# Paired expert buffers, a split last weight transfer and routing transfers on another queue in a one-core vision-transformer layer

### What is the reference?

```python
logits = jnp.einsum('bsd,ed->bse', x, gate_w) + gate_b
probs = jax.nn.softmax(logits, axis=-2)
vals_t, idx_t = jax.lax.top_k(probs.transpose(0, 2, 1), K)        # 8 tokens for each expert
...
merged = jnp.einsum('bked,bke->bed', tok, vals)                   # one row for each image and expert
h = jnp.einsum('bei,eih->beh', jnp.concatenate([merged, ones], -1), w1)   # w1: 32 x 257 x 1024
h = jax.nn.gelu(h, approximate=False)
o = jnp.einsum('bej,ejo->beo', jnp.concatenate([h, ones], -1), w2)        # w2: 32 x 1025 x 256
out_tok = jnp.einsum('beo,bke->bkeo', o, vals).reshape(b, K * E, d)
out = jnp.zeros_like(x).at[jnp.arange(b)[:, None], flat_idx].add(out_tok)
```

### What was edited?

Groups 2 to 6 keep their four buffers, but each buffer now holds two whole experts of w1 (or w2) instead of a half of four, in runs of 8 KB. TensorE waits for both buffers of a layer before it starts on that layer, and sync refills them when both are used. The very last chunk (group 7, second half of w2) is loaded in two transfers of 1 MB with runs of 2 KB, and TensorE waits for the second behind half of the products. The bias product of group 0 moves from the place behind the attention output to the place behind the second half's logits, the dummy products around it change from 12, 4, 12 to 16, 4, 5, and the bias products use all 128 rows (`pick` grows from 128 KB to 512 KB). The small transfers of the routing weights are issued by sync instead of ScalarE.

```diff
@@ -47,6 +47,7 @@
 NCHUNK = NG * PARTS
 NBUF = 10
 EARLY = 4
+PAIRED = range(2, NG - 1)
 TABLES = 128 + 2 * E + 2 * S + 7
 XROWS = 112
 SELS = 256 + B
@@ -140,9 +141,9 @@
         last_sel = [hi_flat[:, B * S + 128 * k:B * S + 128 * (k + 1)] for k in range(2)]
         image_mask = hi_flat[:, B * S + 256:B * S + SELS]
         pm_last = ckv_dup[:, 0:2 * B * S].rearrange("p (k b s) -> p k b s", k=2, b=B)
-        bias1 = r_av[0:E, 0:HID]
-        bias2 = r_av[0:E, HID:HID + D]
-        sel_sb = r_av[0:E, HID + D:HID + D + NG * 128]
+        bias1 = r_av[:, 0:HID]
+        bias2 = r_av[:, HID:HID + D]
+        sel_sb = r_av[:, HID + D:HID + D + NG * 128]
         hg = r_p[:, 0:HID]
         hT = r_p[:, 1024:2048].rearrange("p (k n) -> p k n", k=8)
         o_sb = r_ot[:, 0:2 * D].rearrange("p (g n) -> p g n", g=2)
@@ -252,12 +254,26 @@
 
 
             def load(q):
-                e, part, k = GE * (q // PARTS), q % PARTS, q % NBUF
-                if part < 2:
-                    src = w1[e:e + GE, 0:D, :].rearrange("e (p c) h -> c p e h", c=2)[part]
+                gr, part, k = q // PARTS, q % PARTS, q % NBUF
+                e = GE * gr
+                if gr in PAIRED:
+                    e += 2 * (q % 2)
+                    dst = chunk[k].rearrange("p (e n) -> p e n", e=2)
+                    if part < 2:
+                        src = w1[e:e + 2, 0:D, :].rearrange("e (p c) h -> p e (c h)", c=2)
+                    else:
+                        src = w2[e:e + 2, 0:HID, :].rearrange("e (p k) d -> p e (k d)", k=8)
                 else:
-                    src = w2[e:e + GE, 0:HID, :].rearrange("e (p i k) d -> i p e (k d)", i=2, k=4)[part - 2]
-                sp.dma_start(chunk[k].rearrange("p (e n) -> p e n", e=GE), src).then_inc(s_buf[k], 16)
+                    dst = chunk[k].rearrange("p (e n) -> p e n", e=GE)
+                    if part < 2:
+                        src = w1[e:e + GE, 0:D, :].rearrange("e (p c) h -> c p e h", c=2)[part]
+                    else:
+                        src = w2[e:e + GE, 0:HID, :].rearrange("e (p i k) d -> i p e (k d)", i=2, k=4)[part - 2]
+                if q == NCHUNK - 1:
+                    sp.dma_start(dst[:, :, 0:2 * D], src[:, :, 0:2 * D]).then_inc(s_buf[k], 16)
+                    sp.dma_start(dst[:, :, 2 * D:4 * D], src[:, :, 2 * D:4 * D]).then_inc(s_end, 16)
+                else:
+                    sp.dma_start(dst, src).then_inc(s_buf[k], 16)
 
             for q in range(EARLY):
                 load(q)
@@ -270,14 +286,25 @@
             sp.dma_start(hi_flat[:, B * S:B * S + SELS], sel).then_inc(s_sel, 16)
 
             sp.wait_ge(s_otm, 2 * NM)
-            sp.dma_start(bias1, w1[:, D:D + 1, :].rearrange("e a h -> (e a) h")).then_inc(s_bias, 16)
-            sp.dma_start(bias2, w2[:, HID:HID + 1, :].rearrange("e a h -> (e a) h")).then_inc(s_bias, 16)
+            sp.dma_start(bias1[0:E, :], w1[:, D:D + 1, :].rearrange("e a h -> (e a) h")).then_inc(s_bias, 16)
+            sp.dma_start(bias2[0:E, :], w2[:, HID:HID + 1, :].rearrange("e a h -> (e a) h")).then_inc(s_bias, 16)
             sp.dma_start(sel_sb, pick).then_inc(s_bias, 16)
             load(NBUF - 1)
 
+            sp.wait_ge(s_pool1, 1)
+            for half in range(2):
+                sp.wait_ge(s_pm, half + 1)
+                for i in range(4):
+                    sp.dma_start(pm_e[64 * half:64 * half + E, HB * half:HB * (half + 1), :].rearrange("p (q i) s -> p i q s", i=4)[:, i, :, :],
+                                 pm_pad[half][32 * i:32 * i + 32, :, 0:S]).then_inc(s_pme, 16)
+
             for q in range(NBUF, NCHUNK):
                 gr, part = (q - NBUF) // PARTS, (q - NBUF) % PARTS
-                if part == 0:
+                if gr in PAIRED and part < 2:
+                    sp.wait_ge(s_hid, 2 * gr + 2)
+                elif gr in PAIRED:
+                    sp.wait_ge(s_o, gr + 1)
+                elif part == 0:
                     sp.wait_ge(s_w1a, gr + 1)
                 elif part == 1:
                     sp.wait_ge(s_hid, 2 * gr + 2)
@@ -564,14 +591,6 @@
                 act.activation(pmT[half][0:ROWS, :, :].rearrange("p q n -> p (q n)"), bank[(4, 7)[half]][0:ROWS, 0:256],
                                ACT.Copy).then_inc(s_pmte, 1)
 
-            def pm_by_expert(half):
-
-                act.wait_ge(s_pool1, 1)
-                act.wait_ge(s_pm, half + 1)
-                for i in range(4):
-                    act.dma_start(pm_e[64 * half:64 * half + E, HB * half:HB * (half + 1), :].rearrange("p (q i) s -> p i q s", i=4)[:, i, :, :],
-                                  pm_pad[half][32 * i:32 * i + 32, :, 0:S]).then_inc(s_pme, 16)
-
             def merged_out(half):
                 act.wait_ge(s_mg, half + 1)
                 act.activation(merged[:, 2 * half, :], bank[(4, 2)[half]][:, 0:D], ACT.Copy).then_inc(s_mge, 1)
@@ -593,7 +612,6 @@
             router_exps(0)
             heads_out(1, 6)
             pm_turned_out(0)
-            pm_by_expert(0)
             heads_out(1, 7)
             merged_out(0)
             attn_out(1)
@@ -601,7 +619,6 @@
             hn2_turned_out(1)
             router_exps(1)
             pm_turned_out(1)
-            pm_by_expert(1)
             merged_out(1)
             merged_turned_out(1)
             act.wait_ge(s_mte, 4)
@@ -952,13 +969,13 @@
             turn_merged(0)
             for t in range(4, NT):
                 turn_back(t)
-            bias(0)
-            keep_warm(12, 2)
+            keep_warm(16, 2)
             for t in range(4, NT):
                 turn_hn2(t)
             keep_warm(4, 2)
             logits(1)
-            keep_warm(12, 2)
+            bias(0)
+            keep_warm(5, 2)
             turn_pm(1)
             keep_warm(2, 2)
             merge(1)
@@ -988,6 +1005,22 @@
 
             def wait_chunk(q):
                 pe.wait_ge(s_buf[q % NBUF], 16 * (q // NBUF + 1))
+
+            def w1_part(gr, c, j, n):
+
+                if gr in PAIRED:
+                    q, at = PARTS * gr + j // 2, 2 * HID * (j % 2) + c * HID + n * 512
+                else:
+                    q, at = PARTS * gr + c, j * HID + n * 512
+                return chunk[q % NBUF][:, at:at + 512]
+
+            def w2_part(gr, k, j):
+
+                if gr in PAIRED:
+                    q, at = PARTS * gr + 2 + j // 2, 2 * HID * (j % 2) + k * D
+                else:
+                    q, at = PARTS * gr + 2 + k // 4, j * HID + (k % 4) * D
+                return chunk[q % NBUF][:, at:at + D]
 
             def group(gr):
@@ -1004,12 +1037,13 @@
                            pm_e[:, HB * half:HB * (half + 1), :].rearrange("p b s -> p (b s)"),
                            start=True, stop=True).then_inc(s_rep, 1)
                 for c in range(2):
-                    q = PARTS * gr + c
-                    wait_chunk(q)
+                    wait_chunk(PARTS * gr + c)
+                    if gr in PAIRED and c == 0:
+                        wait_chunk(PARTS * gr + 1)
                     for n in range(2):
                         for j in range(GE):
                             last = mm(bank[n][32 * j:32 * j + 32, :], mT[:, c, GE * gr + j, :],
-                                      chunk[q % NBUF][:, j * HID + n * 512:j * HID + (n + 1) * 512],
+                                      w1_part(gr, c, j, n),
                                       start=False, stop=(c == 1), skip_group_check=True)
                         if c == 1:
                             last.then_inc(s_hid, 1)
@@ -1031,14 +1065,16 @@
                     last.then_inc(s_th, 1)
                 mm(bank[3][:, 0:D], sel_sb[:, 128 * gr:128 * (gr + 1)], bias2, start=True, stop=False, skip_group_check=True)
                 for kk in range(2):
-                    q = PARTS * gr + 2 + kk
                     pe.wait_ge(s_the, 2 * gr + kk + 1)
-                    wait_chunk(q)
+                    wait_chunk(PARTS * gr + 2 + kk)
+                    if gr in PAIRED and kk == 0:
+                        wait_chunk(PARTS * gr + 3)
                     for k in range(4 * kk, 4 * kk + 4):
+                        if gr == NG - 1 and k == 6:
+                            pe.wait_ge(s_end, 16)
                         for j in range(GE):
                             last = mm(bank[3][32 * j:32 * j + 32, 0:D], hT[:, k, 32 * j:32 * j + 32],
-                                      chunk[q % NBUF][:, j * HID + (k % 4) * D:j * HID + (k % 4 + 1) * D], start=False,
-                                      stop=(k == 7), skip_group_check=True)
+                                      w2_part(gr, k, j), start=False, stop=(k == 7), skip_group_check=True)
                     last.then_inc((s_w2a, s_o)[kk], 1)
                     if kk == 0 and gr == 6:
                         for k in range(2):
@@ -1453,7 +1489,7 @@
     mask[0:NPATCH] = mask[64:64 + NPATCH] = 1.0
 
     sel = np.zeros((128, SELS), np.float32)
-    pick = np.zeros((E, NG * 128), np.float32)
```

(2 more changed lines are left out.)

### What did one profiled run look like?

The page is one execution under the profiler, slowest core; times in us unless marked ns, Lnnn a source line. Parts: engine busy times, 40 slices in busy tenths (PEclk is TensorE's granted clock), DMA queues, the critical chain, the costliest instruction groups (busy, mean ns, idle before and its releaser), DMA issues.

```text
span 315.5 us, 5767 instructions
## 1 busy us (share of the span) xinstructions
PE 272.0 (86%) x2384; PEld 165.9 (53%) x2384; DVE 144.4 (46%) x383; ACT 75.9 (24%) x148; POOL 69.7 (22%) x77
## 2 busy tenths in 40 slices
PE   0299889998999899999979789898989987689974
PEld 0298665575567566655448544445354443254442
DVE  4798988985998655066363311101010210210013
ACT  3528556113121534343120130101011010010100
POOL 4050337956899311120000020000000000000000
PEclk9999999999999979999987999989999999989999
DMA  7999970000000002999262059999999999999943
GB/s 199 386 319 404 409 284 0 2 0 3 1 2 0 2 2 58 415 385 415 83 193 113 6 171 391 392 409 385 408 386 397 397 388 409 386 411 406 410 173 116
DMA packets 20634, 76.65 MB, mean 243 GB/s; under 512 B 1824, under 2 KB 2752, under 8 KB 20352
## 3 DMA queue, kind: packets, MB, share of 16 engines
q1 hardware_dynamic: 19200, 75.81, 63.4%
q10 hardware_dynamic: 1408, 0.47, 0.6%
HBM read 74.89 MB, written 0.92 MB: 240 GB/s over the span
## 4 chain that ended last, share of the span: by engine, by line
PE 45%; DVE 20%; DMA 11%; SPq 10%; ACT 4%; ACTq 3%; issue 3%; POOL 1%; DVEq 0%; POOLq 0%
SPq L260 10%; DMA w_ring<-in_w 8%; PE bank L1039 7%; PE bank L770 6%; PE bank L1011 4%; PE bank L709 4%; PE bank L631 4%; PE bank L784 3%; PE bank L938 3%; DMA tab<-in_tables 3%; DVE w_ring L1181 3%; PE bank L761 3%; PE bank L1030 2%; ACTq L1415 2%; ACTq L572 2%
## 5 line engine op out<-in xcount | busy, mean ns | idle before, releaser
L631 PEld LDWEIGHTS bank<-tab 128*128 128x128 f32 x346 | 44.8, 209 | 13.1 <-issue 12.0
L631 PE MATMUL bank<-tab 128*128 128x128 f32 x346 | 48.3, 297 | 2.3 <-DVE small L1112 1.6
L1392 DVE COPY r_p<-bank 128x512 f32<-128x512 f32 x16 | 11.1, 691 | 70.4 <-PE bank L1030 70.4
L616 ACT ACTIVATE r_p<-bank 128x512 f32<-128x512 f32 x16 | 8.9, 595 | 104.4 <-PE bank L1011 104.4
L1039 PE MATMUL bank<-w_ring,r_p 128*32 128x256 f32 x480 | 29.4, 393 | 2.5 <-DMA w_ring<-in_w 2.5
L1011 PE MATMUL bank<-w_ring,r_pt 128*32 128x512 f32 x224 | 26.9, 616 | 3.0 <-DMA w_ring<-in_w 2.9
L1039 PEld LDWEIGHTS bank<-w_ring,r_p 128*32 128x32 f32 x480 | 15.1, 113 | 15.8 <-issue 7.5
L1181 DVE TENSOR_TENSOR w_ring<-bank,tab 128x296 f32<-128x296 f32 x48 | 20.2, 457 | 5.8 <-PE bank L709 5.5
L709 PE MATMUL bank<-w_ring 128*64 128x296 f32 x128 | 19.4, 423 | 2.3 <-ACT ckv_dup L437 1.3
L770 PE MATMUL bank<-r_ot,r_av 128*128 128x296 f32 x64 | 20.1, 439 | 0.5 <-ACT r_ot L481 0.5
L1397 DVE COPY r_ot<-bank 128x256 f32<-128x256 f32 x8 | 3.4, 424 | 37.1 <-PE bank L1039 37.1
(11 more groups left out here) (158 smaller groups left out, 382.4 us busy)
## 6 DMA issues: line engine op xcount, KB each, us to landing
w_ring<-in_w SPq DMA_DIRECT2D x29, 2048.0 KB, 24.3
r_z<-in_w SPq DMA_DIRECT2D x3, 2048.0 KB, 24.4
w_ring<-in_x SPq DMA_DIRECT2D x4, 672.0 KB, 11.0
w_ring<-in_wup SPq DMA_DIRECT2D x1, 1536.0 KB, 12.5
r_av<-in_wvo SPq DMA_DIRECT2D x1, 1536.0 KB, 19.5
out<-resid SPq DMA_DIRECT2D x4, 224.0 KB, 2.5
w_ring<-in_tokw SPq DMA_DIRECT2D x1, 768.0 KB, 9.0
r_lo<-r_ot ACTq DMA_DIRECT2D x48, 8.0 KB
```

Source lines behind the costliest of these rows:

```text
L631: mm(bank[b][:, 0:128], ident[:, :], ident[:, :], start=True, stop=True)
L1392: v.tensor_copy(hT[:, 4 * k:4 * k + 4, :].rearrange("p k n -> p (k n)"), bank[2][:, :]).then_inc(s_the, 1)
```

### How long did it take before?

| | before |
|---|---|
| time, median of 3 (lowest to highest) | 317.21 us (315.22 to 319.49) |
| profiled execution: time, span | 317.42 us, 315.5 us |
| TensorE busy, share of the span | 272.0 us, 86% |
| mean granted clock of TensorE | 0.973 |
| DMA traffic, mean rate over the span | 76.65 MB, 243 GB/s |
| DMA rate from 127 to 132 us (4 KB runs of w1) | 417 GB/s |
| DMA rate from 172 to 183 us | 6 GB/s |
| ScalarE's issues of line 572 in the chain of waits | 154.87 to 157.57 us and 177.05 to 180.04 us |
| transfer of `pick` in the chain of waits | 160.27 to 162.65 us |

### What did the forecast say?

The prediction took weight transfers to bound the kernel from about 186 us to the end. Restart about 6 us, rate 2 us and tail 1 us summed to 9 us, giving 308.5 us, range 304.0 to 313.0 us.

### Did it help?

The kernel now needs 1.0% less time.

| | before | after |
|---|---|---|
| time, median of 15 runs (lowest to highest) | 316.79 us (313.31 to 320.76) | 312.58 us (310.20 to 316.27) |
| ratio to before, 95% interval | | 0.9897 (0.9866 to 0.9928) |
| profiled execution's span | 315.5 us | 310.8 us |
| mean granted clock of TensorE | 0.973 | 0.967 |
| DMA packets of the sync queue | 19200 | 15344 |

What follows compares the result with a forecast made beforehand.

Steps and rivals of the forecast that it cites:

- TensorE is faster than the stream and only follows: From about 186 us to the end: TensorE is faster than the weight transfers at 396 GB/s, which bound the kernel.
- Waiting for both buffers of a layer costs nothing, since ten buffers stay ahead of the stream: In the paired groups: the waits for both buffers and the later refills should cost nothing.
- The restart: At group 0, for which the weight stream waits: moved bias 3.6 us, ScalarE's issues 1.5 and 1.0 us, together about 6 us.
- the issues taken from ScalarE behind the routing: After the routing: ScalarE, issuing transfers, copies merged rows at 180.08 us, VectorE its share at 178.56 us; gain 1.5 us.
- The 1.0 us counted for such issues in the first half: In the first half: four issues held ScalarE for 2.7 us while TensorE's merge ran, so 1.0 us was counted.
- The rate: Stream of 18 paired chunks: 8 KB runs halve the packets, 95 us at 396 GB/s, 90.5 at 417; 2 us counted.
- The tail: Behind the last landing: 32 matmul records take 1.97 us, half of them now run before it; gain 1 us.

### Why was the prediction wrong?

The forecast was 308.5 us, 9 us less than before; measured were 312.58 us, a ratio of 0.9897 (0.9866 to 0.9928). The main cause: TensorE, not the weight stream, sets the end of the changed kernel. Group 6 now waits for both buffers of w2 together, and a scatter of 3.6 to 4.4 us (products that add the outputs of earlier groups back to their tokens) stands behind that joint wait. It used to run between the two halves of w2 and while the second was still landing. Moving only that scatter ahead of the wait took the kernel from 311.26 to 306.54 us on one chip, from 0.9889 (0.9835 to 0.9943) to 0.9733 (0.9693 to 0.9773) of before.

- **"TensorE is faster than the stream and only follows": true before the change, but only by 0.59 us.** TensorE then waited 2.92 us for a chunk of group 6's w1, until 274.69 us, not again until 304.94 us, and then 0.59 us for the last chunk. That margin was all that could be added to TensorE's work behind its last long wait, and the prediction did not look at it. After the change TensorE reached the last 16 records about 5.0 us after their weights had landed (302.0 and 297.0 us).
- **"Waiting for both buffers of a layer costs nothing, since ten buffers stay ahead of the stream": the step that failed, and the reason given did not bear on it.** Ten buffers did keep the stream fed; it ran at 403 to 414 GB/s through the joint waits. But the price is paid by TensorE. The landing that starts its last unbroken work was a chunk of w1 at 274.6 us before and the second buffer of w2, two chunks further on, at 276.1 us after. Behind it stand 34.7 us (276.1 to 310.8) instead of 40.9 us (274.6 to 315.5). The difference, 6.2 us less work minus 1.5 us later, is the 4.7 us by which the spans of the two profiled executions differ. With group 6 alone put back to chunks of four experts and single waits, TensorE followed the stream again: it waited 1.34 us for the last chunk, and the kernel took 308.24 us, 0.978 (0.9573 to 0.9987) of before.
- **The restart (group 0, which starts the stream again, comes earlier), forecast 6 us: near.** Group 0 started 5.5 us earlier (176.56 for 182.04 us). From the attention's last products to group 0 it took 15.9 us for 21.0. In six other traces with this part unchanged it took 15.9 us five times and 16.7 us once, with a granted clock of 0.92; that is 5.1 us, against one trace of the kernel before. About 3.3 us of the 5.1 are products that ran slowly in that trace: the bias products took 3.71 us and the 24 dummy records behind them 4.49 us, where the same take 1.91 and 2.94 us at full clock. Whether other executions of the kernel before were as slow there is not shown. Another 1.5 us are the issues taken from ScalarE behind the routing: from the turning of the routing weights to group 0 it took 4.06 us (172.50 to 176.56) instead of 5.55 (176.49 to 182.04). The 1.0 us counted for such issues in the first half is not shown: those last products started at 160.63 us for 161.00, and between 158.50 and 162.97 us in the six other traces.
- **The rate, forecast 2 us: right in kind and near in size.** With 8 KB runs the stream moved 406 and 405 GB/s from 205 to 235 us; before, and with the pairs alone taken back, it moved 395 to 397, about 2% less. The 20 paired chunks have half the packets: the sync queue moved 15344 in the changed kernel and 20464 with the pairs taken back, 256 fewer for each chunk of 512 runs of 4 KB. Whether the number of packets is what makes the difference in rate is not shown. From the start of group 0 to the last landing it took 120.4 us (176.56 to 297.0) for 123.4 (182.04 to 305.4), and 123.6 with the pairs taken back: 3.0 us. The last landing came 8.4 us earlier, so the stream did what was forecast.
- **The tail (half of the last chunk's products run ahead of the last landing), forecast 1 us: hidden.** In the changed kernel TensorE reaches the last chunk after it has landed, and its 64 records run without a wait in 3.66 us. With group 6 unpaired or the scatter moved, 16 records (1.07 us) stand behind the last landing, where 32 (1.93 us) stood before: the term is right once the stream limits.
- **The clock, not forecast.** After its 2.93 us pause for group 6 TensorE's first 32 records took 3.64 us, and 1.93 us at full clock; the granted clock was 0.50 over those 3.64 us and 0.82 over the 15 us from 265 us. In two executions of the change the slow products cost 2.4 and 1.3 us of the 5.0 and 3.8 us by which TensorE came after the last landing. Dummy products in the pause removed the slow products, yet the kernel took 311.28 us, 0.9881 (0.9777 to 0.9985) of before, and TensorE still came 3.0 us after the landing. So the order of the work holds 2.5 to 3.0 us in each of the three traces, and the clock the rest; how they share the difference in the measured times is not settled.

Group 5's joint wait, with 6.17 us of products (granted clock 0.58) that take 3.66 us at 1.00, cost nothing at the end: with group 6 alone unpaired it was still there (6.32 us), and TensorE nevertheless waited for the last chunk. Taking back all pairs while keeping the rest gave 312.1 us, 0.9877 (0.9739 to 1.0014) of before, no different from the change within what that interval can tell. Once the scatter is moved, the ratio of 0.9733 makes 8.4 us of the 315.47 us of before on that chip, near the sum that was forecast. So the terms were sized well, as far as traces show it (no run takes the restart or the tail back alone); the order of work behind the last landings had been left out.

### What carries over to other kernels?

Where a stream of transfers bounds a kernel, follow the consuming engine back from the end to its last long wait, and see how much later than the last landing it would be if that wait ended later or more work stood behind it. Here the margin was 0.59 us. Merging two waits into one moves the start of everything that ran between them; first move work that needs neither transfer ahead of the joint wait. Here that was the difference between 1% and 2.7%.

### What did the runs show of the hardware?

The bias products on 128 rows and on 32 rows took the same time: four records took 1.91 us in the chain of waits of both kernels (at 202.40 us after the change and at 209.53 us before, at a granted clock of 1.00). In the kernel before four such records took 3.71 us after TensorE's 1.00 us wait for `pick`, with a granted clock of 0.51 over them and of 0.72 from 160 to 172 us; after the change that stretch had 1.00. No run shows whether the wait for `pick` made the clock fall there.

A pause of 1.52 us, behind 2.39 us of dummy products, left the next products at a granted clock of 1.00 (1.93 us for 32 records). Pauses of 2.93 and 2.96 us without them were followed by 3.64 and 3.19 us for the same 32, at 0.50 and 0.58. The length of the pause alone does not tell: in the kernel before, a pause of 1.92 us without dummy products left them at 1.93 us (263.87 us, granted clock 1.00), and one of 1.00 us was followed by the slow bias products.
